# Experts' values stored once and read twice, mix weights in 16 small transfers

### What is the reference?

```python
gate_v = jnp.einsum('btc,hec->bthe', x, Ws)
w, sel = jax.lax.top_k(gate_v, K)                  # K = 2 of 8 experts
mix_v = jnp.einsum('bthk,bthke->bthe', jax.nn.sigmoid(w), one_hot(sel))
proj_v = jnp.einsum('btc,edc->bted', x, Wv)        # the experts' values
v = jnp.einsum('bthe,bted->bhtd', mix_v, proj_v)   # the heads' values
scores = jnp.einsum('bhid,bhjd->bhij', q * scale, k)
attn = jnp.einsum('bhij,bhjd->bihd', softmax(scores), v)
```

### What was edited?

The experts' values go to DRAM once in place of twice: one store of 512 KB a unit in place of two. The load of a unit's 128 partitions becomes two transfers of 64 partitions, both from that one copy. For this the partitions are reordered from (token, part, expert) to (part, token, expert). The mix weights of one token and one part now lie on 8 neighbouring partitions in place of 16 for both parts, so `bd` is loaded by 16 transfers of 8 KB a unit in place of 8 of 16 KB. Sizes of packets on loading stay (256 bytes for experts' values, 32 bytes for mix weights), and so does their number. The arithmetic is the same.

```diff
-        pv_dram = scratch("pv_dram", (T, 2, E * 2 * D))
+        pv_dram = scratch("pv_dram", (T, E * 2 * D))
...
-                pe.wait_ge(pv_loaded[s], past[f"pv_loaded{s}"] + 16 * (u // 2 + 1))
-                pe.wait_ge(bd_loaded[s], past[f"bd_loaded{s}"] + 16 * GT * (u // 2 + 1))
+                pe.wait_ge(pv_loaded[s], past[f"pv_loaded{s}"] + 32 * (u // 2 + 1))
+                pe.wait_ge(bd_loaded[s], past[f"bd_loaded{s}"] + 32 * GT * (u // 2 + 1))
...
-                    for half in range(2):
-                        dst = pv_dram[u * 2 * P:(u + 1) * 2 * P, half, :].rearrange("(n p) c -> p n c", p=P)
-                        sp.dma_start(dst, pv_st[:, s].rearrange("p n e w d -> p n (e w d)")).then_inc(pv_stored[s], 16)
-                    stores["pv"][s] += 32
+                    dst = pv_dram[u * 2 * P:(u + 1) * 2 * P, :].rearrange("(n p) c -> p n c", p=P)
+                    sp.dma_start(dst, pv_st[:, s].rearrange("p n e w d -> p n (e w d)")).then_inc(pv_stored[s], 16)
+                    stores["pv"][s] += 16
...
-                    sp.dma_start(pvr[:, s].rearrange("p g w d -> p g (w d)"),
-                                 pv_dram[t].rearrange("(g t) w (e c) -> (t w e) g c", t=GT, e=E)).then_inc(pv_loaded[s], 16)
+                    for w in range(2):
+                        sp.dma_start(pvr[w * D:(w + 1) * D, s].rearrange("p g w d -> p g (w d)"),
+                                     pv_dram[t].rearrange("(g t) (e c) -> (t e) g c", t=GT, e=E)).then_inc(pv_loaded[s], 16)
...
                     for k in range(GT):
-                        sp.dma_start(bd[k * 2 * E:(k + 1) * 2 * E, s, :, k * H:(k + 1) * H],
-                                     mix_dram[t].rearrange("(g t) r h -> t r g h", t=GT)[k]).then_inc(bd_loaded[s], 16)
+                        for w in range(2):
+                            r = w * D + k * E
+                            sp.dma_start(bd[r:r + E, s, :, k * H:(k + 1) * H],
+                                         mix_dram[t].rearrange("(g t) r h -> t r g h", t=GT)[k, w * E:(w + 1) * E]).then_inc(bd_loaded[s], 16)
```

More of the change, by code:

```diff
@@ L406, in gates_act @@
                     if n % 2 == 0 and u >= 2:
-                        act.wait_ge(pv_stored[u % 2], past[f"pv_stored{u % 2}"] + 32 * (u // 2))
+                        act.wait_ge(pv_stored[u % 2], past[f"pv_stored{u % 2}"] + 16 * (u // 2))
                     act.wait_ge(sem["gate_ready"], past["gate_ready"] + 2 * n + 1)
@@ L1098, in switch_attention @@
             for s in range(2):
-                for name, total in (("pv_stored", 32 * UNITS // 2), ("mix_stored", 64), ("pv_loaded", 16 * UNITS // 2),
-                                    ("bd_loaded", 16 * GT * UNITS // 2), ("v_stored", 16 * UNITS // 2), ("v_loaded", 16 * GT * H // 2),
+                for name, total in (("pv_stored", 16 * UNITS // 2), ("mix_stored", 64), ("pv_loaded", 32 * UNITS // 2),
+                                    ("bd_loaded", 32 * GT * UNITS // 2), ("v_stored", 16 * UNITS // 2), ("v_loaded", 16 * GT * H // 2),
                                     ("a_loaded", 64 + 128 * (H // 2 - 1)), ("b_loaded", 32 + 112 * (H // 2 - 1)), ("o_stored", 16 * 2 * H)):
```

### Where does the old version spend its time?

How to read it: one execution, slowest core, us unless ns; L and a number is a source line. 1 busy time by engine, 2 the same in 40 slices (tenths; PEclk the granted TensorE clock), 3 DMA queues, 4 the chain that set the end, 5 groups by cost and what they waited for, 6 DMA issues and landing times. The chain is left out here.

```text
span 4218.2 us, 84221 instructions
## 1 busy us (share of the span) xinstructions
PE 3788.9 (90%) x33931; PEld 2487.4 (59%) x33931; DVE 3436.4 (81%) x4806; ACT 3200.8 (76%) x5294; POOL 69.3 (2%) x47
## 2 busy tenths in 40 slices
PE   5689999999999979999999976799999999999776
PEld 2346666666666746666666662366666666666655
DVE  6559999999999758888888836599999999998465
ACT  5578988988888558887777846688888988887322
POOL 0000000000000000000000000000000000000011
PEclk8799999999999989999999998999999999999888
DMA  4853323232232100000000018733323233231200
GB/s 134 246 124 48 46 38 52 38 48 43 41 48 35 18 21 1 1 2 1 1 1 1 1 37 238 193 37 48 43 40 49 39 46 42 40 50 18 57 1 11
DMA packets 555716, 208.52 MB, mean 49 GB/s; under 512 B 470832, under 2 KB 528304, under 8 KB 553280
## 3 DMA queue, kind: packets, MB, share of 16 engines
q1 hardware_dynamic: 555328, 203.13, 26.9%
HBM read 114.72 MB, written 88.08 MB: 48 GB/s over the span
## 5 line engine op out<-in xcount | busy, mean ns | idle before, releaser
L1019 DVE TENSOR_TENSOR prob<-prob 128x1024 f16<-128x1024 f32 x1024 | 1348.2, 1365 | 148.6 <-ACT prob L916 144.2
L910 ACT ACTIVATE fold<-psum 128x512 f16<-128x512 f32 x2048 | 1194.1, 613 | 187.1 <-PE psum L777 176.4
L808 PE MATMUL psum<-vpack,prob 128*128 128x129 f16 x8192 | 1139.5, 221 | 49.1 <-DVE prob L1019 42.6
L810 PE MATMUL psum<-vpack,prob 128*128 128x129 f16 x8192 | 1135.4, 220 | 0.0
L916 ACT ACTIVATE prob<-psum 128x1024 f32<-128x1024 f32 x1024 | 1049.4, 1030 | 27.3 <-PE psum L791 27.3
L808 PEld LDWEIGHTS psum<-vpack,prob 128*128 128x128 bf16 x8192 | 798.2, 98 | 237.9 <-DVE prob L1019 118.2
L810 PEld LDWEIGHTS psum<-vpack,prob 128*128 128x128 f16 x8192 | 803.3, 98 | 205.8 <-issue 2.1
L777 PE MATMUL psum<-qkv 128*128 128x512 f16 x2048 | 780.9, 384 | 78.5 <-ACT fold L910 42.5
L790 PE MATMUL psum<-qkv 128*128 128x512 f16 x2048 | 777.6, 380 | 5.3 <-ACT prob L916 3.0
L791 PE MATMUL psum<-qkv 65*128 65x512 f16 x2048 | 782.2, 382 | 0.0
L1005 DVE TENSOR_TENSOR fold<-fold 128x2048 f16<-128x2048 f16 (+2 forms) x768 | 599.1, 780 | 119.8 <-ACT fold L910 102.3
(11 more groups left out here) (220 smaller groups left out, 4323.4 us busy)
## 6 DMA issues: line engine op xcount, KB each, us to landing
qkv<-qk_dram SPq DMA_DIRECT2D x108, 256.0 KB, 4.8
qkv<-qk_dram SPq DMA_DIRECT2D x336, 64.0 KB, 4.2
pv_dram<-arena SPq DMA_DIRECT2D x32, 512.0 KB, 5.0
qk_dram<-prob SPq DMA_DIRECT2D x32, 512.0 KB, 6.8
v_dram<-arena SPq DMA_DIRECT2D x16, 1024.0 KB, 5.1
vpack<-v_dram SPq DMA_DIRECT2D x256, 64.0 KB, 4.1
o_dram<-o_now SPq DMA_DIRECT2D x128, 128.0 KB, 2.5
arena<-o_dram SPq DMA_DIRECT2D x128, 128.0 KB
```

The source lines that it names most:

```text
L808: pe.matmul(o_ps[:, b, 0:2 * D + 1], p_hi(i)[:, cols], v, start=kt == 0 and b % 2 == 0, stop=False, skip_group_check=True)
L810: mm = pe.matmul(o_ps[:, b, 0:2 * D + 1], p_lo(i)[:, cols], v, start=False, stop=kt == NT - 1, skip_group_check=True)
L910: act.activation(fold[:, gr % 2, i % 2, kc * QC:(kc + 1) * QC], banks0[p % 3] if first(n) else work[p % 2], ACT.Copy, scale=1.0 / MAX_UNIT ...
L1019: dve.tensor_tensor(p_lo(i), prob[:, i % PB, :], p_hi(i), ALU.subtract).then_inc(sem["lo_done"], 1)
```

### How fast was the old version?

| | before |
|---|---|
| measured time, median of 3 | 4219.97 us |
| profiled execution, its own time | 4219.96 us |
| its span | 4218.2 us |
| TensorE matmul busy | 3788.9 us (90%) |
| VectorE busy | 3436.4 us (81%) |
| ScalarE busy | 3200.8 us (76%) |
| DMA, queue q1 | 555328 packets, 203.13 MB, 26.9% of 16 engines |
| `pv_dram<-arena` (store of experts' values) | x32, 512.0 KB each |

### Did it help?

Slower: a run takes 0.61% more time than it did.

The changed kernel takes 4243.57 us (median of 3, 4241.78 to 4245.23) where the kernel before took 4219.97 us: a ratio of 1.0061 (95% interval 1.0042 to 1.0081), 23.6 us slower. The forecast was 4240 us.

What follows compares the result with a forecast made beforehand. The prediction took SyncE's issue order to limit the two preludes: first row maxima 5 to 10 us later plus 3 to 4 us behind them, some 10 us a layer, 20 us for both, giving 4240 us, range 4212 to 4264.

Steps and rivals of the forecast that it cites:

- The cause: issues, not bytes: SyncE's queue in the preludes: eight more mix issues a unit, priced by issue rather than bytes, make the kernel slower; chance 0.65.
- The price of an issue: Mix loads on SyncE's queue: 0.56 us each at 16 KB, say 0.45 us at half the packets, 3 us more a unit.
- the prediction's way to a faster kernel: Mix issues of 8 KB cost half of 16 KB, only saved stores count: about 4205 us; faster by over 0.2%: 0.18.
- The term put at nothing: Each unit's load of experts' values: its second transfer hides in the stall and adds no time.
- The first loss: First row maxima, waiting for queries and keys of head 0: net start 5 to 10 us later.
- The stores of units 4 to 7: SyncE's queue ahead of the queries of head 0: dropping half of these stores gives back about 4.5 us.
- The term that failed: Just before the queries, DMA engines saturated: a megabyte not written at 334 to 352 GB/s saves about 3 us.
- The term that was mis-sized: Behind the first row maxima: two more pairs of units, each about 7 us longer, part slack; 3 to 4 us a layer.
- The sum: Both preludes together: some 10 us a layer, 20 us for both layers, predicted time 4240 us.

### Why was the prediction right in its sum and its cause, and off in three terms?

**The cause: issues, not bytes.** The prediction said that eight more mix issues a unit lengthen the one in-order queue, and that the time ends slower. That held. The kernel before with only its mix weights loaded by 16 transfers of 8 KB took 4252.72 us, 34.3 us more than the 4218.42 us beside it, while the same bytes were moved in the same number of packets. The full change without the small mix transfers, which does the same work but mixes the values from the wrong experts, took 4211.27 us, 7 us less than the kernel before. So the main cause of the 23.6 us is the doubled number of mix issues on SyncE's queue. The Trainium skill, in "Perfetto Trace Analysis", section "What 'DMA-bound' means", counts the sequencer that issues transfers among the things a kernel can be bound on, told by a track solid with DMA slices. The trace agrees: from 82.34 to 158.6 us of the kernel before the queue has gaps of hardly more than 2 us, and TensorE's 12.56 us of idle time end on transfers that are issued in it from 144.73 us on, behind the loads of four units.

**The price of an issue: close.** The prediction took 0.56 us an issue of 16 KB, and 0.45 us for one of half the size, 3 us more a unit. In unit 1 of the kernel after, fifteen issues of 8 KB take 7.12 us, 0.475 us each; in unit 2 of the kernel before with only the mix transfers doubled it is (12.16 - 5.89) / 15 = 0.42 us, the first of the 16, 5.89 us, left out as the stall behind the load. So an issue of half the bytes costs 0.75 to 0.85 of one of all, not a half; the prediction's way to a faster kernel, that it costs a half, was shut. The eight units of the first layer hold the queue 101.9 us in place of 78.2 us, 3.0 us more a unit. The Trainium skill, in "DMA: Bandwidth & Descriptors", section "Issuing engines are not separate DMA queues", calls the time to initiate a transfer usually small beside the transfer. Taken one by one, the mix transfers of the kernel before agree: a median of 0.49 us to issue and 2.9 us from issue to landing. But the issues stand one behind the other: in unit 2 of the kernel after, 16 of them hold the queue 9.15 us for 128 KB in all.

**The term put at nothing: the load of the experts' values in two transfers, which the prediction took to hide in the stall that a load causes.** With the experts' values stored once and loaded by two transfers, and the mix weights by 8 as before, the eight units of the first layer hold the queue 82.8 us in place of 78.2 us, 0.6 us more a unit; the 16 mix issues make the other 2.4 us of the 3.0. In units 0 to 3, ahead of the queries, the load in two was hidden as forecast (39.0 against 38.7 us); in units 4 to 7 it was not (43.9 against 39.5 us).

**The first loss, the first row maxima, which wait for the queries and keys of head 0, issued in that queue behind the loads of units 0 to 3: forecast 5 to 10 us later, measured 4.07 us in the first layer and 5.1 us in the second (against that layer's own start).** Units 0 to 3 hold the queue 49.8 us in place of 38.7 us, 11.1 us more (forecast 12). The stores of units 4 to 7 take 3.12 us in place of 8.69 us, 5.6 us less (forecast 4.5). That leaves 5.5 us; that only 4.07 us were measured is in part because the first load starts earlier, at 81.00 us in place of 82.34 us.

**The term that failed: 3 us from a megabyte not written.** The prediction gave that for DMA engines that are saturated just before the queries. From the first issue of the queries to the first row maximum there were 156.10 - 144.73 = 11.37 us before, 11.91 us after, 11.82 us after but with the mix weights loaded by 8 transfers, and 11.93 us after but with the second store put back. The written megabyte does not show in it. What a store costs is its time in the queue: the kernel with the second store put back took 11.8 us more than the full change, and in its first layer the queries were issued 5.52 us later. In this stretch the DMA engines moved 279 GB/s before and 285 GB/s after, at a share of 1.03 in both, so they were full either way. Why those 11.4 to 11.9 us stay although fewer bytes precede them was not tried, nor whether a store holds the queue so long because the engines are full.

**The term that was mis-sized: 3 to 4 us a layer of loss behind the queries of head 0.** It measured 7.0 us in the first layer and 8.2 us in the second. The prediction counted 7 us a pair of units there and took most as slack, without following the queue to its end. The last store of heads' values stands behind 2 MB of queries and keys in that queue; the issue of these moved from 234.88 to 247.05 us, up against it, and the time from its issue to the first load behind it grew from 5.3 to 13.0 us, as long as it takes to land. With the 16 small transfers in units 4 to 7 alone, and nothing else changed, the kernel before took 4230.28 us, 11.9 us more, and only the wait for the heads' values grew, from 1.13 to 6.68 us, while the first row maxima were not late.

**The sum.** Forecast were some 10 us a layer; measured are 11.1 and 13.3 us. The first loss came out at the low end of its forecast or just below it, the second at about twice its forecast, and the two misses offset each other. So the cause was foreseen, and that the sum came within 4 us of the measured 4243.57 us is in part luck.

### What carries over to other kernels?

On a queue that issues almost without gaps ahead of a wait, count the transfers, not the bytes: here a mix transfer of 8 KB cost up to 0.475 us and one of 16 KB 0.56 us of queue, so the same load in twice the transfers held the queue up to 1.7 times as long by its issues (16 x 0.475 against 8 x 0.56 us). A second copy of data that costs one more store a unit can be cheaper than the layout without it, if that layout splits many small loads. And follow a delayed queue to its last entry: slack at one wait can be lost where two large stores come to stand side by side.

### What did the runs show of the hardware that was not expected?

The load of experts' values by two transfers of 64 partitions took more packets for the same bytes, against what the description of the change said of their number. The page counts 45056 more in all and 65536 more under 512 bytes, 16 x 4096, while 16384 fewer lie between 512 bytes and 2 KB. All of the change but the stores comes with that load: 600384 packets with the mix weights loaded by 8 transfers and all else as in the full change, 555328 in the kernel before with only the mix transfers doubled. Even so the former was 7 us faster than before; taking from it the stores' 11.8 us, measured by putting one a unit back, leaves an estimate of 4 to 5 us over both layers for the load in two.

Part of the stall behind a large load moved from the first mix issue to the load itself. In unit 1 of the kernel before, the issue of the load took 0.68 us and the first mix issue behind it 4.38 us; in unit 1 of the kernel after, the two issues of the load took 2.09 us and the first mix issue 2.53 us. In unit 3 it was 0.69 and 5.76 us before, 5.56 and 1.30 us after, and of the 5.56 us the load's second issue took 4.92 us. SyncE's queue, unit 3, first the kernel before, then the kernel after:

```profile
128.09 0.69 SPq L529 DMA_DIRECT2D arena<-pv_dram  x1
128.82 5.76 SPq L534 DMA_DIRECT2D shared<-mix_dram  x1
```

```profile
132.59 4.92 SPq L529 DMA_DIRECT2D arena<-pv_dram  x1
137.56 1.30 SPq L536 DMA_DIRECT2D shared<-mix_dram  x1
```

The long time is shown by whatever issue comes next in the queue; it is read here as the load's, since it appears on the load's second issue as soon as there is one.
